# Graph layer over an 8192 x 8192 matrix: five of eight column regions transposed by VectorE instead of four

### What does this kernel compute?

```python
def reference(x, adj, W_in, W_out):            # x (8192,128), adj (8192,8192), W (128,128), all float32
    def message(X, A, W):
        deg = jnp.sum(A, axis=1, keepdims=True)
        return (A / jnp.where(deg > 0, deg, 1.0)) @ X @ W
    h = jnp.maximum(layernorm(x), 0.0)
    return x + message(h, adj, W_in) + message(h, adj.T, W_out)
```

### What was edited?

Regions 1, 2, 3, 5 and 6 become quad (before 1, 2, 5, 6). Of 64 units in a panel TensorE transposes 24 and VectorE 40 (before 32 and 32), interleaved as 3 in 8. The two pairs of PSUM banks `tr` and `col_t` become one ring of four, used by unit number. Loads are placed block by block; region loads go in after blocks 0, 2, 5, 8 and 11. The loads of panel 1 no longer stand behind the wait for all stores of h: only `load_hp(2)` waits for all, `load_hp(1)` for the one chunk it reads. In the last panel the sum of column degrees and the guard against zero move to GpSimd, and VectorE keeps the reciprocal; the order in which chunks are finished is worked out by rule.

```diff
-    PLAIN_REGIONS, QUAD_REGIONS = (0, 3, 4, 7), (1, 2, 5, 6)
+    PLAIN_REGIONS, QUAD_REGIONS = (0, 4, 7), (1, 2, 3, 5, 6)
+    REGION_AFTER = {0: 0, 2: 1, 5: 2, 8: 3, 11: 4}
+    PLAIN_UNITS = [k for k in range(UNITS) if k * PLAIN_TILES % UNITS < PLAIN_TILES]
+    QUAD_UNITS = [k for k in range(UNITS) if k not in PLAIN_UNITS]
...
-        tr = [pb("tr0"), pb("tr1")]
+        col_t = [pb(f"col_t{n}") for n in range(RING)]
...
-        col_t = [pb("col_t0"), pb("col_t1")]
...
+            def load_hp(p):
+
+                if p == 1:
+                    sp.wait_ge(first_hp_stored, 16 * 2)
+                if p == 2:
+                    sp.wait_ge(h_stored, 16 * 2 * (sum(transfers(c) for c in CHUNKS) - 1))
                 wait(sp, row_used, UNITS * (p - 1))
...
+            def load_block(p, b):
+
+                chunk = ROW_ORDER[b]
+                kind, i = chunk
+                if plain(chunk):
+
+                    wait(sp, transposed, PLAIN_TILES * p + Q * (i - 1))
+                    loaded = plain_loaded[i % BUFS]
+                else:
+
+                    before = ROW_SLOT["quad", (i - BUFS) % QUADS] + (0 if i >= BUFS else -BLOCKS)
+                    wait(sp, row_lo_done, UNITS * p + Q * before + Q)
+                    loaded = quad_loaded[i % BUFS]
+                first_col = BW * block_of(chunk)
+                sp.dma_start(block_buffer(chunk), adj_panels[p][:, :, first_col:first_col + BW]).then_inc(loaded, 16)
 
             def load_region(p, j):
 
-                wait(sp, col_t_done, HALF * p + 2 * Q * (j - 1))
+                turn = REGIONS * p + j
+                wait(sp, col_t_done, REGION_TILES * (turn - 1))
...
-            load_pairs(0, None)
-            store_h(BLOCKS - 2)
-            store_h(BLOCKS - 1)
-            sp.wait_ge(h_stored, 16 * 2 * (BLOCKS // 2 + Q * BLOCKS // 2))
-            load_hp(1, 1)
...
+            for p in range(1, PANELS):
+                for b in range(BLOCKS):
+                    load_block(p, b)
+                    if b in REGION_AFTER:
+                        load_region(p, REGION_AFTER[b])
+                    if p == 1 and b == 1:
+                        store_h(BLOCKS - 2)
+                        store_h(BLOCKS - 1)
+                    if b == Q * 2 and p < LAST:
+                        load_hp(p + 1)
...
+                    if p == LAST and k % Q == 0 and k // Q in FINISHED_IN:
+                        column_degrees(FINISHED_IN[k // Q])
+
+            def column_degrees(chunk):
+
+                c, turn = CHUNKS.index(chunk), FINISH_ORDER.index(chunk)
+                tiles = slice(Q * c, Q * c + Q)
+                if turn == 0:
+                    pool.wait_ge(colsum_added, LAST + 1)
+                pool.wait_ge(col_hi_done, UNITS * LAST + LAST_UNIT[chunk] + 1)
+                nc.gpsimd.tensor_tensor(col_deg[:, tiles], colsum[:, tiles, LAST % 2], coltotal[:, tiles],
+                                        ALU.add).then_inc(col_deg_done, 1)
...
-                    transposes = k % 2 == 0 and not (last and ahead >= UNITS)
+                    transposes = ahead % UNITS in PLAIN_UNITS and not (last and ahead >= UNITS)
...
+            def invert_degrees(chunk):
+
+                c = CHUNKS.index(chunk)
+                dve.wait_ge(col_safe_done, FINISH_ORDER.index(chunk) + 1)
+                nc.vector.reciprocal(col_rdeg[:, Q * c:Q * c + Q], col_safe[:, Q * c:Q * c + Q]).then_inc(col_step, 1)
...
-                    if k % 2 == 0:
+                    if k + 1 in QUAD_UNITS:
 
                         wait(dve, col_hi_done, unit - 2)
                         wait(dve, col_lo_done, unit - 2)
-                        transpose_odd(p, k + 1)
+                        transpose_quad(p, k + 1)
```

More of the change, by code:

```diff
@@ L52, in gnn_layer_kernel @@
     BLOCKS = N // BW
[L53 removed]
     TILES = N // P
     UNITS = Q * BLOCKS
[L56 to L57 removed]
+    WINDOW = 2 * Q
+    WINDOWS = UNITS // WINDOW
     BUFS = 2
@@ L70, in gnn_layer_kernel @@
[L70 to L73, removed]
+    PLAINS, QUADS = 2 * len(PLAIN_REGIONS), 2 * REGIONS
+    PLAIN_TILES, QUAD_TILES = Q * PLAINS, Q * QUADS
+    PLAIN_UNITS = [k for k in range(UNITS) if k * PLAIN_TILES % UNITS < PLAIN_TILES]
+    QUAD_UNITS = [k for k in range(UNITS) if k not in PLAIN_UNITS]
+    FIRST_UNIT = {("plain", i): PLAIN_UNITS[Q * i] for i in range(PLAINS)}
@@ new lines, in gnn_layer_kernel @@
+    FIRST_UNIT.update({("quad", i): QUAD_UNITS[Q * i] for i in range(QUADS)})
+    LAST_UNIT = {("plain", i): PLAIN_UNITS[Q * i + Q - 1] for i in range(PLAINS)}
+    LAST_UNIT.update({("quad", i): QUAD_UNITS[Q * i + Q - 1] for i in range(QUADS)})
+    CHUNKS = sorted(FIRST_UNIT, key=lambda chunk: FIRST_UNIT[chunk])
+    ROW_ORDER = {FIRST_UNIT["plain", i] // Q: ("plain", i) for i in range(PLAINS)}
+    ROW_ORDER.update(zip([b for b in range(BLOCKS) if b not in ROW_ORDER], [("quad", i) for i in range(QUADS)]))
@@ new lines, in gnn_layer_kernel, with whole, finishable @@
+    ROW_SLOT = {ROW_ORDER[b]: b for b in range(BLOCKS)}
+    KEPT = ("plain", PLAINS - 1)
+    def whole(chunk):
+        return [chunk] if chunk[0] == "plain" else [("quad", chunk[1] // 2 * 2), ("quad", chunk[1] // 2 * 2 + 1)]
+    def finishable(chunk):
+        return max(max(ROW_SLOT[c] for c in whole(chunk)) + 2, LAST_UNIT[chunk] // Q + 1)
+    FINISHED_IN = {}
+    for b in range(2, BLOCKS):
+        ready = [c for c in CHUNKS if finishable(c) <= b and c not in FINISHED_IN.values() and c != KEPT]
+        if ready:
+            FINISHED_IN[b] = min(ready, key=finishable)
@@ L75, in gnn_layer_kernel @@
+    EARLY = list(FINISHED_IN.values())
+    TAIL = [c for c in CHUNKS if c not in EARLY and c != KEPT]
+    FINISH_ORDER = EARLY + TAIL + [KEPT]
+    assert D == P and PANELS == BLOCKS and UNITS % RING == 0 and PLAINS % BUFS == 0 and QUADS % BUFS == 0
+    assert CHUNKS[0] == ("plain", 0) and PLAIN_REGIONS[0] == 0 and PLAIN_REGIONS[-1] == N // REGION - 1
+    assert len(TAIL) <= RING - 1
     adj_panels = adj.rearrange("(n p q) j -> n p q j", p=P, q=Q)
@@ L84, in panel_rows, with plain, block_of, quad_rows @@
         return rows_of.rearrange("(n p q) d -> n p (q d)", p=P, q=Q)[p]
[L86 to L97, removed]
+    def plain(chunk):
+        return chunk[0] == "plain"
+    def block_of(chunk):
+        return 2 * (PLAIN_REGIONS if plain(chunk) else QUAD_REGIONS)[chunk[1] // 2] + chunk[1] % 2
+    def quad_rows(rows_of, chunk, a):
+        region, half = QUAD_REGIONS[chunk[1] // 2], chunk[1] % 2
         return rows_of.rearrange("(g a m s) d -> g a s m d", a=Q, m=2 * Q, s=S)[region, a][:, Q * half:Q * half + Q, :]
@@ L102, in flat, with place, transfers @@
         return tiles.rearrange("p q d -> p (q d)")
-    def place(c):
-        return Q * (c // 2) + (0 if plain(c) else QUAD_TILES)
+    def place(chunk):
+        return Q * chunk[1] + (0 if plain(chunk) else PLAIN_TILES)
+    def transfers(chunk):
+        return 1 if plain(chunk) else Q
     ctx = ExitStack()
@@ L128, in gnn_layer_kernel @@
         rowsum = sb("rowsum", [P, 2, Q, BLOCKS])
-        even = sb("even", [P, BUFS, Q, BW])
-        odd = sb("odd", [P, BUFS, Q, BW])
+        plain_nat = sb("plain_nat", [P, BUFS, Q, BW])
+        quad_nat = sb("quad_nat", [P, BUFS, Q, BW])
         squares = sb("squares", [P, BUFS, BW // S, SPAN])
@@ L170, in gnn_layer_kernel @@
         y_stored = sem("y_stored")
-        y_loaded = [sem(f"y_loaded{n}") for n in range(4)]
+        y_loaded = [sem(f"y_loaded{n}") for n in range(BUFS + len(TAIL))]
         out_stored = sem("out_stored")
@@ L235, in out_tile, with block_buffer, block_loaded @@
[L235 to L245, removed]
+        def block_buffer(chunk):
+            return (plain_nat if plain(chunk) else quad_nat)[:, chunk[1] % BUFS]
+        def block_loaded(eng, p, chunk):
+            per_panel = (PLAINS if plain(chunk) else QUADS) // BUFS
+            loaded = (plain_loaded if plain(chunk) else quad_loaded)[chunk[1] % BUFS]
+            eng.wait_ge(loaded, 16 * (per_panel * p + chunk[1] // BUFS + 1))
@@ new lines, in row_tile, with col_chunk, h_count, y_tile @@
+        def row_tile(k):
+            return block_buffer(ROW_ORDER[k // Q])[:, k % Q, :]
+        def col_chunk(k):
+            if k in PLAIN_UNITS:
+                e = PLAIN_UNITS.index(k)
+                return ("plain", e // Q), e % Q
+            d = QUAD_UNITS.index(k)
+            return ("quad", d // Q), d % Q
+        def h_count(chunk):
+            return max(CHUNKS.index(c) for c in whole(chunk)) + 1
+        def y_tile(chunk):
+            if chunk == KEPT:
+                return rows[:, :, :]
+            if chunk in TAIL:
+                return plain_nat[:, PLAINS % BUFS, TAIL.index(chunk), :].rearrange("p (q d) -> p q d", d=D)
+            return (hp_hi, hp_lo)[EARLY.index(chunk) % 2][:, 0].bitcast(F32)
@@ L247, in kept_tiles, with out_tile, y_sem, y_transfers @@
+        def out_tile(chunk):
```

(155 more changed lines are left out.)

198 lines of the change are left out of this document (92 added, 106 removed).

### What did one profiled run look like?

How to read it: one execution, slowest core, us unless ns; L and a number is a source line. 1 busy time by engine, 2 the same in 40 slices (tenths; PEclk the granted TensorE clock), 3 DMA queues, 4 the chain that set the end, 5 groups by cost and what they waited for, 6 DMA issues and landing times. The chain is left out here.

```text
span 1785.1 us, 28374 instructions
## 1 busy us (share of the span) xinstructions
PE 1722.6 (96%) x8448; PEld 1487.5 (83%) x8448; DVE 1319.7 (74%) x2298; ACT 1303.0 (73%) x4152; POOL 1308.2 (73%) x1030
## 2 busy tenths in 40 slices
PE   5888999999999999999999999999999999999987
PEld 4777888888888888888888888888888888888765
DVE  6986777777777777777777777777777777777877
ACT  4676777777777777777777777777777777776553
POOL 3666777777777777777777777777777777777553
PEclk9898999999999999999999999999999999999999
DMA  9977897788798779879878887987888797788762
GB/s 288 313 233 220 264 269 232 248 271 241 237 272 260 233 245 279 240 233 280 242 242 248 269 246 232 290 235 242 256 256 252 228 293 239 239 264 252 247 197 65
DMA packets 320505, 441.39 MB, mean 247 GB/s; under 512 B 24672, under 2 KB 176480, under 8 KB 320352
## 3 DMA queue, kind: packets, MB, share of 16 engines
q1 hardware_dynamic: 304224, 423.19, 78.6%
q10 hardware_dynamic: 16128, 16.39, 3.0%
HBM read 422.97 MB, written 16.52 MB: 246 GB/s over the span
## 5 line engine op out<-in xcount | busy, mean ns | idle before, releaser
L352 POOL TENSOR_TENSOR row_lo<-even,row_hi 128x512 fp32r<-128x512 f32 x512 | 659.8, 1299 | 236.7 <-ACT row_hi L550 236.7
L352 POOL TENSOR_TENSOR row_lo<-odd,row_hi 128x512 fp32r<-128x512 f32 x512 | 658.5, 1295 | 225.2 <-ACT row_hi L550 225.2
L561 ACT ACTIVATE col_hi<-tr 128x512 fp32r<-128x512 f32 x512 | 306.2, 598 | 376.4 <-PE tr L366 376.3
L366 PE MATMUL tr<-ident,even 128*128 128x128 f32 x2048 | 557.8, 273 | 9.6 <-DMA even<-in_adj 9.6
L805 DVE TENSOR_TENSOR col_lo<-col_t,col_hi 128x512 fp32r<-128x512 f32 x512 | 353.1, 690 | 233.1 <-ACT col_hi L561 233.1
L805 DVE TENSOR_TENSOR col_lo<-tr,col_hi 128x512 fp32r<-128x512 f32 x512 | 351.6, 687 | 204.4 <-ACT col_hi L561 179.0
L448 PE MATMUL out<-col_hi,h_hi 128*128 128x512 f32 x1024 | 450.1, 440 | 31.7 <-DVE col_lo L805 25.7
L366 PEld LDWEIGHTS tr<-ident,even 128*128 128x128 f32 x2048 | 411.6, 201 | 29.8 <-issue 10.0
L450 PE MATMUL out<-col_hi,h_lo 128*128 128x512 f32 x1024 | 409.6, 400 | 0.0
L449 PE MATMUL out<-col_lo,h_hi 128*128 128x512 f32 x1024 | 402.1, 393 | 0.0
L788 DVE STREAM_TRANSPOSE col_t<-squares 128x512 f32<-128x512 f32 x512 | 366.1, 715 | 14.8 <-DMA squares<-in_adj 14.8
(11 more groups left out here) (74 smaller groups left out, 1737.0 us busy)
## 6 DMA issues: line engine op xcount, KB each, us to landing
even<-in_adj SPq DMA_DIRECT2D x128, 1024.0 KB, 6.0
squares<-in_adj SPq DMA_DIRECT2D x1024, 128.0 KB, 5.3
odd<-in_adj SPq DMA_DIRECT2D x128, 1024.0 KB, 7.8
rows<-in_x ACTq DMA_DIRECT2D x16, 256.0 KB, 2.6
hp_hi<-h_hi_rows SPq DMA_DIRECT2D x15, 256.0 KB, 7.7
hp_lo<-h_lo_rows SPq DMA_DIRECT2D x15, 256.0 KB, 8.3
y_rows<-rows ACTq DMA_DIRECT2D x15, 256.0 KB, 6.7
acc<-in_x SPq DMA_DIRECT2D x8, 256.0 KB, 8.6
```

The costliest lines, as they stand in the source:

```text
L352: nc.gpsimd.tensor_tensor(row_lo[:, k % RING, :], row_tile(k), row_hi[:, k % RING, :].bitcast(F32), ALU.subtract).then_inc(row_lo_done, 1)
L366: return nc.tensor.transpose(tr[k // 2 % 2][:, P * t:P * t + P], source.rearrange("p (k c) -> p c k", c=Q)[:, tile, :], ident[:, :])
L561: nc.scalar.activation(col_hi[:, slot, :], source, ACT.Copy, accum_out=colsum[:, Q * c + tile, half:half + 1]).then_inc(col_hi_done, 1)
```

### What were the times without the change?

| | before |
|---|---|
| time, median of 3 | 1789.96 us |
| profiled execution, its own time | 1786.85 us |
| span in the profile | 1785.1 us |
| busy: PE / PEld / DVE / ACT / POOL | 1722.6 / 1487.5 / 1319.7 / 1303.0 / 1308.2 us |
| moved by DMA | 441.39 MB, mean 247 GB/s |
| mean granted clock of TensorE | 0.991 |

### Faster or slower?

Run time went down by 4.5%.

The kernel after takes 1709.68 us (median of four runs, 1704.13 to 1710.66) beside 1789.9 us before: ratio 0.9547, 95% interval 0.9525 to 0.9568. Its profiled execution has a span of 1702.3 us, the lower end of its runs, so distances between traces can be some 5 us larger than those between medians.

The account below looks back on a forecast made before the run. The prediction took TensorE to bound the middle of the run and DMA the first two panels. It summed 1790 - 52 + 3 + 0 - 3 = 1738 us, range 1722 to 1764.

Parts of the forecast that it names:

- the transposes taken from TensorE in fourteen panels: Fourteen later panels: eight fewer transposing units on TensorE, 0.46 us each, save 3.7 us a panel, 52 us in all.
- waits on DMA: Later panels: quad columns loaded twice make DMA 94% busy, causing a few short waits, about 3 us lost in all.
- the first two panels: Panels bounded by DMA at 286 to 293 GB/s: cost of more data and the gains cancel, zero net.
- the small degree operations in the last: Last panel, where TensorE is not full: small degree operations leaving VectorE give perhaps 3 us.
- up to 15 us for more data: First two panels, bounded by DMA: 4.2 MB more to load cost up to 15 us.
- fewer transposes on TensorE: First two panels: fewer transposes give back 7 us against the cost of more data.
- the earlier loads of the second panel: First two panels: loading the second panel earlier gives back about as much as the 7 us from fewer transposes.

### Why was the forecast right in its direction and too small in its size?

The forecast was 1738 us: 1790 - 52 for the transposes taken from TensorE in fourteen panels (the last one among them), + 3 for waits on DMA, 0 for the first two panels, - 3 for the small degree operations in the last. The kernel took 1709.7 us. The main cause of what was missed is that these small operations, held on VectorE behind GpSimd's work, were worth 26 us and not 3.

| gain in us | forecast | measured |
|---|---|---|
| panels 0 and 1 | 0 | 13.6 in the traces, about 10 by the medians |
| panels 2 to 14 | 48 (13 x 3.7) | 49.6 |
| last panel | 6.7 (3.7 + 3) | 19.2 |
| waits on DMA in the middle | -3 | 0 |

The "about 10" is what the 78.7 us between the medians (1788.4 before and 1709.7 after) leave beside 49.6 and 19.2.

- **The step that failed is the price of the small operations in the last panel.** In the last panel each of sixteen column blocks ("chunks") gets the degrees it is divided by from four small operations on 128x4 elements: a sum, the maximum with zero (the max), a one in place of a degree of zero (the guard), and the reciprocal. The change left VectorE the reciprocal alone, and the forecast gave "the small degree operations that leave VectorE" 3 us. With only these operations put back on VectorE the changed kernel took 1735.8 us instead of 1709.7, so they are worth 26 us there; moved alone in the kernel before they gain 20 us (1788.8 to 1768.9). The term was sized as if operations on 128x4 elements were short. They were not: the max and the guard against zero took 1.2 us each in the median, about as long as what was left of the GpSimd subtraction (1.29 us) beside them, and twelve of the sixteen of each were held so. The forecast priced an operation by its shape and did not look for its own row; the groups of the kernel before had it (mean 938 and 947 ns for 128x4 elements, 30 us in sum).
- **A second error of the same panel hid part of the first.** The forecast had the transposes gain 3.7 us in the last panel as in the others. With the degrees still on VectorE, five regions transposed there instead of four, with the orders that follow from it, made this panel 7 us longer (153.5 us, before 146.4); with the degrees moved, 2 us shorter (127.2 us, beside 129.2 with four regions). So about 11 us of the 23 that the small operations were under-priced by are hidden in the total; that is luck. More transposes on VectorE paid in the middle, and did not pay where VectorE was held.
- **That it is a hold behind GpSimd, and of certain operations only, is shown.** With max and guard left out and two reciprocals of the same shape in their places, with the same waits, the kernel took 1710.3 us, as the one with everything on GpSimd, and each reciprocal 178 ns, also when it ran wholly inside a subtraction. The held ones end with GpSimd's subtraction to within 0.04 us (1662.46 beside 1662.43), and take 0.16 to 0.17 us where no subtraction runs. The plain sum of two inputs in SBUF at the end of a panel was held as well: 1.34 to 1.36 us fourteen times, 0.215 us the one time it fell between two subtractions. The Trainium skill, SBUF — State Buffer, section "Who interferes with whom", says the same: `tensor_scalar` can enter a two-port mode, which needs the port pair shared with GpSimd, an operation of VectorE with two inputs in SBUF contends for the shared read port with a GpSimd instruction that reads SBUF, and whoever issues first has the pair for the whole instruction. Here the `tensor_scalar` (the max, one input), the `scalar_tensor_tensor` (the guard, two inputs in SBUF) and the sum (two inputs) were held, and the reciprocal, with one input, was not. Of these two reasons only the first fits the max, with its one input; which of them applies to the guard no run here separates.
- **Why 2.4 us of VectorE cost TensorE anything.** VectorE's transpose for the next unit stands behind them in its order. In the last panel of the kernel before, ScalarE waited 24.8 us in all for VectorE's transposes (12 times, up to 2.3 us); in the changed one 3.5 us, and 28.2 us with the degrees put back on VectorE. GpSimd had room for them: its four operations take 0.20 to 0.23 us each, 0.86 us a chunk, and it still waited 34.8 us in the last panel for ScalarE.
- **The first two panels: what was to cancel did not.** The forecast named DMA as the bound, charged up to 15 us for more data, and credited 7 us for fewer transposes on TensorE and about as much for the earlier loads of the second panel, zero in sum. The earlier loads, no longer behind the wait for all stores of h, are shown to be worth some 5 to 6 us (6.3 us, to 1715.9, with the wait alone put back; 4.6 us where the degrees stood on VectorE too). A charge of 15 us is not to be seen: with five regions transposed by VectorE, the wait for the stores put back and the degrees on VectorE, the first two panels ended at 264.3 us, before at 266.8. The first panel alone gained nothing then (160.9 us, before 160.7). VectorE is busy 46 of the 50 us from 50 to 100 us before and 48.5 after, with the layer normalisation on it and more transposes than before, which speaks for VectorE as a limit there; this was not tried. In three kernels whose program is the same up to the last panel the first one ended at 152.0, 155.7 and 159.6 us, so the few microseconds that are left here stay open.
- **The middle was right, by its mechanism too.** 3.7 us a panel was forecast from the distance between the starts of units, 1.85 - 1.39 us, times eight; the panels show 3.8 (104.6 to 100.8). The busy time of the transposes (272 ns each, 8.7 us a panel for 32) would have promised more than twice that. DMA at 0.93 of its time brought no waits to speak of: 0.5 us in 1200, where 3 us were charged.
- **The parts in sum.** Regions, ring of banks and orders alone bring 48 us (1788.4 to 1740.4), moving the degrees then 24.5 (to 1715.9) and the unblocked loads 6.3 (to 1709.7). The ring of banks was not tried by itself.

### What carries over to other kernels?

Before work is shifted onto an engine, or a "small" operation is left out of a sum, read its own duration in the stretch in question. An operation on four elements that takes longer than one on 512 is probably waiting for something; whether its end coincides with that of an operation on another engine shows for what, and the same operation replaced by one of another kind tests it. What a change of engine is worth in a saturated pipeline is read from the distance between starts of successive units, not from busy time. Read the first and the last stage of a long loop as stages of their own; here they gave some 29 of 79 us. Before the end of a first stage is compared between two traces, look how far traces of the same program differ there; here it was up to 7.6 us.

### What did the runs show of the hardware?

- A max (`tensor_scalar`) or guard (`scalar_tensor_tensor`) of VectorE on 128x4 fp32 in SBUF took 0.16 to 0.17 us alone and up to 1.22 us while GpSimd subtracted 128x512 tiles; the reciprocal of the same shape took 0.17 to 0.18 us in both cases.
- A sum with two inputs in SBUF on 128x64 took 0.215 us between two subtractions and 1.34 to 1.36 us when it began just after the start of one. The sum on 128x4 in the last panel took 0.13 to 0.15 us in the kernel before, because in each of its turns it fell on the seam between two subtractions or where none ran (at 1661.10 us, with the next beginning at 1661.14).
- Four transposes of 128x128 by TensorE, 272 ns each in the trace, lengthened a unit by 0.46 us, 0.115 us each.
- DMA moved 282 to 283 GB/s at a busy share of 0.93 to 0.94 for over a millisecond, and only one wait for a transfer, of 0.5 us, shows there.
